# Causal self-attention inside a decoder layer: fp32r parts in 64-row halves, with masks off the matmuls and a static order

## The edit

Queries and keys are now split in two fp32r parts. A stack holds three products in 48 rows, plus two rows for the maximum, so two heads stand in rows 0 to 63 and 64 to 127 of the array. The causal mask of a max tile is applied by VectorE in its reduction, and that of a score block by GpSimd on the exponentials. Values are read straight from a tensor that the QKV phase leaves in the layout of the matmul. The order is one list without a loop, made by a small simulation of three engines; the last group runs its chunks in reverse. All groups' loads are issued ahead of the first maxima's small DMA.

```diff
-Q_PART = [0, 1, 2, 0, 1, 0]
-K_PART = [0, 0, 0, 1, 1, 2]
-KROWS = HD * len(Q_PART)
-MROWS = KROWS + 3
+HR = 2
+HALF = P // HR
+KROWS = 3 * HD
+MROWS = KROWS + 2
...
-        parts = ph.sb("parts", [P, SLOTS, 3, CH], BF16)
-        rem = ph.sb("rem", [P, SLOTS, CH])
+        parts = ph.sb("parts", [P, SLOTS, 2, CH], F32R)
...
+def chunk_order():
+    return [(g, qc) for g in range(NG) for qc in (range(NC) if g < NG - 1 else reversed(range(NC)))]
...
+            load(0, 0, 1, first_in)
+            sp.dma_start(future[:, :], io["future"]).then_inc(future_in, 16)
+            load(0, 1, NC, stack_in[0])
+            sp.wait_ge(ones_set, 1)
+            for r in range(HR):
+                sp.dma_start(kst[r * HALF + KROWS:r * HALF + MROWS, :].bitcast(F32).rearrange("a (n t) -> a n t", t=CH),
+                             ones[:, :].bitcast(F32)).then_inc(ones_in, 16)
             sp.dma_start(wout[:, :, :], io["woutT"].rearrange("(k p) f -> p k f", p=P)).then_inc(wout_in, 16)
-            for g in range(NG):
-                for qc in range(NC):
-                    sp.wait_ge(ring_read, rows_at(g, qc) + 1)
-                    for part in range(3):
-                        own = query(g, 0, qc * CH)
-                        sp.dma_start(qst[KROWS + part:KROWS + part + 1, own:own + HG * CH].rearrange("a (n t) -> a n t", t=P),
-                                     nrow[part * NU:(part + 1) * NU, qc % 2, :]).then_inc(nm_in[qc % 2], 16)
-                    if g + 1 < NG and qc == 1:
-                        if g >= 1:
-                            sp.wait_ge(stack_in, g * PARTS_IN)
-                        load(g + 1, 0, NC, stack_in)
+            for g in range(1, NG):
+                load(g, 0, NC, stack_in[g])
+            for ci, (g, qc) in enumerate(chunks):
+                sp.wait_ge(ring_read, ring["rows", ci] + 1)
+                own = query(g, 0, qc * CH)
+                for r in range(HR):
+                    sp.dma_start(qst[r * HALF + KROWS:r * HALF + MROWS, own:own + 2 * CH].bitcast(F32)
+                                 .rearrange("a (n t) -> a n t", t=P),
+                                 nrow[r * NU:(r + 1) * NU, ci % 2, :].bitcast(F32)).then_inc(nm_in[ci % 2], 16)
...
+            for k, (ci, kb, off) in enumerate(steps):
+                if not diagonal_step(k):
+                    continue
+                for pair in range(2):
+                    pool.wait_ge(exp_done, 2 * k + pair + 1)
+                    own = prob[:, k % 3, 2 * pair:2 * pair + 2, off:off + P]
+                    pool.affine_select(out=own, in_=own, pattern=[[0, 2], [1, P]], compare_op=ALU.is_ge, fill=0.0,
+                                       base=0, channel_multiplier=-1).then_inc(masked, 1)
...
-                last = pe.matmul(out, qst[0:KROWS, at(query(r, h, qb * P), P)],
-                                 kst[0:KROWS, at(query(r, h, c * CH), width)], start=True, stop=not diagonal)
-                if diagonal:
-                    last = pe.matmul(out[:, width - P:width], identb[:, :], mask_qk[:, :], start=False, stop=True)
-                return last
+                pe.wait_ge(first_in if g == 0 and qc == 0 else stack_in[g], PARTS_IN)
+                rows = rows_of(h, KROWS)
+                return pe.matmul(banks[:, bank, 0:width], qst[rows, at(query(g, h, qb * P), P)],
+                                 kst[rows, at(query(g, h, c * CH), width)], start=True, stop=True)
...
-                    last = pe.matmul(banks[32 * h:32 * h + 32, O, off:CH], vg[:, kb, h, :], prob[:, s % 3, h, off:CH],
+                    col = (g * HG + h) * VW
+                    last = pe.matmul(banks[32 * h:32 * h + 32, O, off:CH], vh[:, kb, col:col + 32], prob[:, k % 3, h, off:CH],
                                      start=kb == 0, stop=kb == BPC * qc + BPC - 1)
...
+            pe.wait_ge(blank, 1)
+            pe.wait_ge(ones_in, HR * 16)
+            for item in plan.order:
...
-                return dve.tensor_reduce(pmax[:, n, c:c + 1], banks[:, bank, 0:width], AX.X, ALU.max)
+                out = pmax[:, ci % 2, h, qb % BPC, c:c + 1]
+                if u not in junk_of:
+                    return dve.tensor_reduce(out, banks[:, bank, 0:width], AX.X, ALU.max)
...
+                return dve.tensor_tensor_reduce(junk[:, n % 2, 0:width], banks[:, bank, 0:width], future[:, CH - width:CH], 1.0,
+                                                NEGBIG, ALU.add, ALU.max, out)
```

More of the change, by code:

```diff
@@ new lines, in chunk_order, with __init__, weave, ring_cost @@
+def chunk_order():
+    return [(g, qc) for g in range(NG) for qc in (range(NC) if g < NG - 1 else reversed(range(NC)))]
+class Plan:
+    RING = 3
+    SLOTS = 3
+    AFTER = 4
+    def __init__(self):
+        self.chunks = chunk_order()
+        self.tiles, self.steps, self.last_tile, self.first_step, self.last_step = [], [], {}, {}, {}
+        for ci, (g, qc) in enumerate(self.chunks):
+            for qb in range(qc * BPC, (qc + 1) * BPC):
+                for c in range(qc + 1):
+                    for h in range(HG):
+                        self.tiles.append((ci, qb, c, min(CH, (qb + 1) * P - c * CH), h))
+            self.last_tile[len(self.tiles) - 1] = ci
+            self.first_step[ci] = len(self.steps)
+            self.steps += [(ci, kb, off) for q, kb, off in causal_steps() if q == qc]
+            self.last_step[ci] = len(self.steps) - 1
+        self.order = []
+        self.weave()
+        self.ring = {item: n for n, item in enumerate(i for i in self.order if i[0] in ("max", "rows", "out"))}
+    def weave(self):
+        pe = dve = act = 0.0
+        bank_free, pair_free, slot_free = [0.0] * self.RING, [0.0] * 2, [0.0] * self.SLOTS
+        rows_ready, exp_end, value_end, copied = {}, {}, {}, {}
+        maxima = [("max", u) for u in range(len(self.tiles))]
+        score, value, ring_n = 0, 0, 0
+        due, outs, ocopies, splits = [], [], [], []
+        def ring_cost(item):
+            return 100 + 1.04 * self.tiles[item[1]][3] if item[0] == "max" else 250 if item[0] == "rows" else 800
+        while maxima or due or outs or ocopies or value < len(self.steps):
+            head = None
+            if due and (due[0][0] <= 0 or not maxima):
+                head = due[0][1]
+            elif outs and (copied[outs[0][1]] <= pe or not maxima):
+                head = outs[0]
+            elif maxima:
+                head = maxima[0]
+            choices = []
+            if score < 2 * len(self.steps):
+                k, pair = score // 2, score % 2
+                ci = self.steps[k][0]
+                if ci in rows_ready and k <= value + self.SLOTS - 1 and not (ocopies and k > self.last_step[ocopies[0]] + 2):
+                    choices.append((max(pe, pair_free[pair], rows_ready[ci]), 0, "score"))
+            if head:
+                ready = max(pe, bank_free[ring_n % self.RING])
+                if head[0] == "out":
+                    ready = max(ready, copied[head[1]])
+                choices.append((ready, 1, "ring"))
+            if value < len(self.steps) and (value, 1) in exp_end:
+                ci, kb, off = self.steps[value]
+                before = copied.get(ci - 1, 0.0) if kb == 0 else 0.0
+                if not (kb == 0 and ci >= 1 and ci - 1 not in copied):
+                    choices.append((max(pe, exp_end[value, 1], before), 2, "value"))
+            if not choices:
+                ci = ocopies.pop(0)
+                self.order.append(("ocopy", ci))
+                act = max(act, value_end[self.last_step[ci]]) + 600
+                copied[ci] = act + 100
+                outs.append(("out", ci))
+                continue
+            start, _, kind = min(choices)
+            pe = start
+            if kind == "score":
+                k, pair = score // 2, score % 2
+                ci, kb, off = self.steps[k]
+                self.order.append(("score", k, pair))
+                pe += 80 + (CH - off) * 0.6
+                done = value_end.get(k - self.SLOTS, 0.0)
+                act = max(act, pe + 60, done) + 200 + 1.667 * (CH - off)
+                pair_free[pair] = act + 60
+                masked = 900 if kb >= BPC * self.chunks[ci][1] else 100
+                exp_end[k, pair] = act + masked
+                score += 1
+                if ocopies and (value_end[self.last_step[ocopies[0]]] <= act or (pair and k == self.last_step[ocopies[0]] + 2)):
+                    ci = ocopies.pop(0)
+                    self.order.append(("ocopy", ci))
+                    act = max(act, value_end[self.last_step[ci]]) + 600
+                    copied[ci] = act + 100
+                    outs.append(("out", ci))
+            elif kind == "value":
+                ci, kb, off = self.steps[value]
+                self.order.append(("value", value))
+                pe += 30 + (CH - off) * 2.05
+                value_end[value] = pe + 100
+                if value == self.last_step[ci]:
+                    ocopies.append(ci)
```

(166 more changed lines are left out.)

296 lines of the change are left out of this document (104 added, 192 removed).

## The program it belongs to

```python
qkv = jnp.einsum('btc,fc->btf', x, w_qkv)          # x: layer-normed, 2048 x 256
q, k, v = jnp.split(qkv, 3, axis=-1)               # 16 heads of 16
att = jnp.einsum('bhqd,bhkd->bhqk', q, k) * D ** (-0.5)
att = jnp.where(causal[None, None], att, -inf)
att = jax.nn.softmax(att, axis=-1)
out = jnp.einsum('bhqk,bhkd->bhqd', att, v)
x = x + out @ w_out.T + b_out
```

## Where the time went without the edit

| What | Value |
|---|---|
| median of 3 runs | 1327.33 us |
| the profiled execution | span 1328.6 us |
| TensorE matmul busy | 1139.3 us (86%) |
| VectorE busy | 913.7 us (69%) |
| ScalarE busy | 709.4 us (53%) |
| GpSimd busy | 229.6 us (17%) |
| attention's first load issued | 61.20 us |
| attention's last scaled output starts | 582.6 us |

### Profiler output for the unedited kernel

How to read it: one execution, slowest core, us unless ns; L and a number is a source line. 1 busy time by engine, 2 the same in 40 slices (tenths; PEclk the granted TensorE clock), 3 DMA queues, 4 the chain that set the end, 5 groups by cost and what they waited for, 6 DMA issues and landing times. The chain is left out here.

```text
span 1328.6 us, 22410 instructions
## 1 busy us (share of the span) xinstructions
PE 1139.3 (86%) x7177; PEld 626.2 (47%) x7177; DVE 913.7 (69%) x1744; ACT 709.4 (53%) x861; POOL 229.6 (17%) x145
## 2 busy tenths in 40 slices
PE   5758999999799999984799998977398998989896
PEld 4623333333233333243699997966243333333334
DVE  7679988888578888229565554659747666666664
ACT  3503556665456566853333332223397888878781
POOL 0170000000000000025400000213523332323331
PEclk9959999999899999996899999886589999999998
DMA  4655104200700000031100000026200000000001
GB/s 125 180 81 82 16 2 63 34 1 2 98 2 2 2 1 1 1 117 52 42 0 0 0 0 9 1 64 130 48 1 1 0 0 0 0 0 0 0 0 64
DMA packets 29703, 40.69 MB, mean 31 GB/s; under 512 B 6145, under 2 KB 22657, under 8 KB 29537
## 3 DMA queue, kind: packets, MB, share of 16 engines
q1 hardware_dynamic: 28944, 39.41, 14.2%
q0 software_dynamic: 688, 0.33, 0.2%
HBM read 25.17 MB, written 8.39 MB: 25 GB/s over the span
## 5 line engine op out<-in xcount | busy, mean ns | idle before, releaser
L652 DVE TENSOR_REDUCE att_pmax<-att_banks 128x1 f32<-128x512 f32 (+3 forms) x640 | 352.1, 604 | 70.7 <-PE att_banks L530 41.9
L632 ACT ACTIVATE att_prob<-att_banks 128x1024 f32<-128x1024 f32 (+3 forms) x320 | 276.0, 895 | 227.0 <-PE att_banks L573 123.2
L530 PE MATMUL att_banks<-att_kst,att_qst 96*128 (+4 forms) x640 | 214.0, 363 | 47.3 <-DMA att_kst<-scratch_qk_parts 19.4
L569 PE MATMUL att_banks<-att_qst,att_kst 99*128 (+4 forms) x640 | 178.8, 352 | 1.5 <-ACT att_prob L632 0.6
L1552 PE MATMUL ffn_banks<-keep_stack,keep_w 96*128 (+1 forms) x512 | 164.3, 444 | 2.5 <-PEq L105 2.4
L1660 DVE SCALAR_TENSOR_TENSOR keep_v<-ffn_banks,keep_b,ffn_wide 128x512 f32<-128x512 f32 x128 | 95.9, 750 | 92.6 <-PE ffn_banks L1571 91.3
L530 PEld LDWEIGHTS att_banks<-att_kst,att_qst 96*128 96x128 bf16 (+1 forms) x640 | 60.8, 98 | 206.5 <-issue 103.3
L1538 POOL TENSOR_TENSOR keep_v<-keep_v 128x1024 f32<-128x1024 f32 x48 | 114.4, 2383 | 233.8 <-DVE keep_v L1660 233.8
L584 PE MATMUL att_banks<-att_prob,att_vg 128*32 128x512 f32 (+3 forms) x1280 | 149.2, 543 | 4.9 <-ACT att_osb L641 4.9
L1628 ACT ACTIVATE keep_attn<-ffn_banks,keep_b 128x1024 f32<-128x1024 f32 x128 | 135.4, 1110 | 32.5 <-PE ffn_banks L1552 30.6
L1628 ACT ACTIVATE ffn_hid<-ffn_banks,keep_b 128x1024 f32<-128x1024 f32 x128 | 135.6, 1110 | 30.8 <-PE ffn_banks L1552 27.6
(11 more groups left out here) (241 smaller groups left out, 1923.8 us busy)
## 6 DMA issues: line engine op xcount, KB each, us to landing
scratch_qk_parts<-qkv_parts SPq DMA_DIRECT2D x32, 192.0 KB, 3.1
att_kst<-scratch_qk_parts SPq DMA_DIRECT2D x18, 256.0 KB, 14.9
keep_stack<-route_th SPq DMA_DIRECT2D x32, 128.0 KB, 2.4
att_qst<-scratch_qk_parts SPq DMA_DIRECT2D x3, 768.0 KB, 9.5
qkv_x<-in_x SPq DMA_DIRECT2D x4, 512.0 KB, 7.9
keep_x<-in_x SPq DMA_DIRECT2D x4, 512.0 KB, 8.3
keep_stack<-route_tl SPq DMA_DIRECT2D x16, 128.0 KB, 2.4
out<-keep_x SPq DMA_DIRECT2D x4, 512.0 KB, 2.9
```

Source lines behind the costliest of these rows:

```text
L530: last = pe.matmul(out, qst[0:KROWS, at(query(r, h, qb * P), P)], kst[0:KROWS, at(query(r, h, c * CH), width)], start=True, stop=not diagonal)
L569: last = pe.matmul(out, kst[0:MROWS, at(query(g, h, kb * P), P)], qst[0:MROWS, at(query(g, h, qc * CH + off), CH - off)], start=True, stop ...
L632: act.activation(prob[:, s % 3, heads, off:CH], banks[:, 2 * pair:2 * pair + 2, off:CH], ACT.Exp, scale=SCALE).then_inc(exp_done, 1)
L652: return dve.tensor_reduce(pmax[:, n, c:c + 1], banks[:, bank, 0:width], AX.X, ALU.max)
```

## Expected

The prediction took TensorE and VectorE as both close to full in attention, with VectorE's maxima as the floor. About 80 us freed less 65 at the start, plus about 5 from a shorter end, saved 20: 1308 us, range 1270 to 1340.

## Timing with the edit

Run time went up by 15.8%.

| | before | after |
|---|---|---|
| median | 1327.40 us (4 runs, 1326.76 to 1328.87) | 1537.45 us (4 runs, 1530.89 to 1548.61) |
| ratio | | 1.158, 95% interval 1.153 to 1.164 |
| span of the profiled execution | 1328.6 us | 1529.1 us |
| first exponential of the attention | 95.5 us | 161.2 us |
| last scaled output starts | 582.6 us | 783.8 us |

What follows compares the result with a forecast made beforehand.

Steps and rivals of the forecast that it cites:

- the overlap: Attention phase: VectorE loses most of its 50.2 us idle before full tiles; its 388 us take 420, not 502, freeing about 80.
- TensorE's busy time was to fall: Attention phase: 512 mask matmuls leave TensorE, half of them the 57.0 us of overlapping spans, and two heads stream together.
- The start: Start of attention: all groups' stacks, 12.6 MB, queue ahead of the first small DMA of maxima; 65 us lost in all.
- a stall of 55 us: Start of attention: no score runs before the first small DMA of maxima, queued behind all stacks; 55 us lost.
- 10 us for a later first tile: Start of attention: first maxima ready near 95 us, later than before, as TensorE also waits for the ones; some 10 us.
- a queue empty near 150 us: SyncE's DMA queue at the start: at 144 GB/s it drains about 90 us after 61 us, near 150 us.
- two heads can stream side by side: TensorE in the attention phase: two heads stream at once, part of the relief behind the 80 us; no size of its own.
- the masked tiles pay about the same: VectorE's maxima in attention: masked tiles cost about what they did; full tiles at 684 ns stay the floor.
- The slower way that was named: Attention phase: full stall, VectorE at its present share, only the shorter end against 65 us; about 1360 us; slower had chance 0.19.

## Afterwards

### Why the prediction was wrong

The forecast was 1308 us, in a range of 1270 to 1340; measured were 1537 us. The main cause is one that it never looked at: the static order. With the rule for placing the output copy mended, and nothing else, the kernel takes 1405 us, 132 us less. With the bulk loads put back behind the maxima's small DMA, and nothing else, it takes 1483 us, 55 us less. Point by point:

**The step that failed was the overlap: that VectorE would lose its waits for TensorE, so that its 388 us of work take 420 us and 80 us are saved. It failed twice.** It took for granted that the new order keeps maxima and scores mixed, as the old one did. It does so for 84 of the 320 pairs of scores. Then the list blocks itself and places about 400 maxima in a row, and the chip shows what that means: 233 us in which ScalarE is busy for 0.6 us, and 243 us in which VectorE is busy for 9.3 us. Where two engines should overlap, their times were added. The list needs no chip: running the planner and counting maxima against scores along it would have shown the hole.

The second failure is under the first one. With both the order and the loads mended, the kernel takes 1345.3 us, 1.1% more than before (interval 0.8% to 1.4%), and the stretch from the first to the last exponential is 493 us long, 484 before: the 80 us are still missing. VectorE's waits before full tiles were to go; they grew from 50.2 to 66.1 us. TensorE's busy time was to fall with the mask matmuls gone; it is 468.8 us in that stretch, 448.7 before.

The granted clock explains much of this. It is at 1.2 GHz for 198 of the 493 us, against 19 of 484 us before. At the pace of its parts at 2.4 GHz the stretch would take about 423 us, where the same estimate gives 474 us for the kernel before. So the low clock takes back about 70 us, and between 39 and 98 us as one counts the work by VectorE or by ScalarE. The parts at the low level are rich in max tiles, and the profile has TensorE 95% busy in them, though the weight loads waited there 44 us for VectorE. The forecast names no clock: it took busy times from a profile at 0.95 and carried them over.

Why the clock was low is known in part. With max tiles that contract over all 128 rows (of other operands) the kernel spent 107 us at the low level, and 215 us with the same tiles over 48 rows; so the half-filled max tiles are a part of the reason. It was no faster, 1358.1 against 1358.4 us, since its parts at the full clock went slower. There two max tiles in opposite halves no longer run side by side: three of them take 0.86 us on average to the next value matmuls, not 0.64, which comes to an estimated 47 us over 640 tiles. What holds the clock down for the other 107 us is open.

**The start, a stall of 55 us and 10 us for a later first tile, came out in size, partly by luck.** The first exponential came 65.7 us later than before (161.2 against 95.5). With the loads of the later groups put behind the maxima's small DMA, it came at 107.0 us, and the kernel was 54.6 us faster. Taken one by one the two terms are 54 us and 11.5 us. But a first tile that is late waits behind the same queue, so with the stall in place the 10 us can't be added: a queue empty near 150 us, as the forecast had it, would have made the start 55 us late in all. The bulk did end near 150 us; then the queue moved some 33 GB/s for another 10 us, and TensorE had the first score's rows at 160 us, after a wait of 46.9 us. The forecast also left out that SyncE itself could not issue: the rows were ready at 110 us, and the first of their two small DMAs was issued at 127.7 us. The wait began at 113.5 us, so 14 us of it passed before the issue and some 33 us between issue and landing. The Trainium skill, "DMA: Bandwidth & Descriptors", section "Queues, rings and completion order", in its text on HWDGE ordering, says that each SDMA engine consumes the descriptors of a ring in their order; the trace agrees, with those 33 us for two DMAs of 8 KB.

**That two heads can stream side by side was right.** In the timeline of TensorE at full clock (start, length), first of the kernel with the order and the loads mended and then of the kernel before, four scores of 512 columns in the halves take 0.58 us to the start of the next tile, and two took 0.44 us before: 145 ns for a head, not 220. These are scores that nothing holds up; of 16 such groups between 355 and 437 us, nine took 0.56 to 0.59 us and the others 0.67 to 0.91 us. TensorE's busy time as a whole did not fall, as said above.

```profile
385.36 0.73 PE L623 MATMUL att_banks<-att_qst,att_kst 50*128 50x512 f32 x4
385.94 0.40 PE L601 MATMUL att_banks<-att_kst,att_qst 48*128 48x512 f32 x2
```

```profile
330.00 0.60 PE L569 MATMUL att_banks<-att_qst,att_kst 99*128 x2
330.44 0.38 PE L530 MATMUL att_banks<-att_kst,att_qst 96*128 x1
```

**That the masked tiles pay about the same was right but for a small term**: 686 ns and 83 ns for the accumulator, 21 us on VectorE over the phase. The mask on GpSimd, 406 ns each and 51 us in all, held TensorE up for 1.9 us.

**The slower way that was named, 1360 us, was the right kind and too small.** It had the stall in full, partly hidden, and VectorE at its old share. The kernel with only the order mended shows what that comes to: 1405 us. Nothing of the 66 us at the start was hidden, and the stretch from the first to the last exponential took 498 us, 14 more than before. The 132 us of the order then come on top.

### What to carry to other kernels

Where a change brings its own static order, unroll the order and look at how the engines' work is mixed along it, before anything is said of their busy shares; a planner that can only release a resource through the action that this resource blocks will run dry somewhere. A small, urgent DMA has to be issued ahead of bulk loads on its queue, even when their bytes are the same as before. And a sum made for TensorE at full clock has to be made for the low level too, when the change empties rows of the array: here the low level cost an estimated 70 us, near the whole gain that was forecast.

### What the runs showed of the hardware

- TensorE can be shown as busy nearly all the time and be at half clock. In the 233 us of max tiles over 48 rows, one per 0.6 us or so, it is 95% busy by the profile and at 0.50 throughout; in the 243 us of scores and values that follow it is 89% busy and at 0.95. The 95% is no proof of a full engine: ends of matmuls are modelled, and the weight loads of the max tiles stood 102 us of the 233 waiting for VectorE to free a bank. Whether the rows or this pace held the clock down in that stretch, no run tells. In the bf16 kernel before, cutting the maxima's rows from 96 to 48 took the clock from 0.98 to 0.90.
- A change between tiles over up to 64 rows and over 128 rows costs about 0.09 us at full clock. The bf16 kernel whose maxima were cut to 48 rows then changes its tiling between maxima and scores; at the pace of its full-clock stretches the phase takes 529 us, not 474, by the same estimate, and the kernel 1426 us, not 1331, with fewer products. The Trainium skill, "TensorEngine Tiling (Array Packing)", Key Properties, says that changing the tiling mode drains the engine; the trace agrees, with 0.32 against 0.23 us from start to start.
- The issue of a DMA can itself take microseconds when much is queued: SyncE needed about 0.42 us for each load at first and up to 4 us from the second group on.
